# In the last stage of a four-block model kernel, one VectorE operation scales and adds the routed product

## What was changed

ScalarE's scaling of the routed product and POOL's addition of `shared` are removed. VectorE does both in one `scalar_tensor_tensor`, right before its own addition of the half in bank 4 or 5, and for that waits for the routed product itself. The semaphore between POOL and VectorE goes.

```diff
@@ POOL
-            def add_shared(b, tile, u):
-
-                pool.wait_ge(S["routed_done"], tile + 1)
-                wait(pool, "r_done", b.down0)
-                pool.tensor_tensor(rb[u][:, :].unsqueeze(1), rb[u][:, :].unsqueeze(1),
-                                   shared[:, bass.ds(tile, 1), :], ALU.add).then_inc(S["both_done"], 1)
...
-                    if b.moe:
-                        with pool.Fori(0, NT // 2) as p:
-                            for u in range(2):
-                                add_shared(b, 2 * p + u, u)
@@ ScalarE
                 def down_pair(b, p, previous):
 
-                    for u in range(2):
-                        tile = 2 * p + u
-                        if b.moe:
-
-                            if u == 0:
-                                wait(act, "route_done", 1)
-                            act.wait_ge(S["route_mm"], tile + 1)
-                            wait(act, "r2_done", tile - 1)
-                            act.activation(rb[u][:, :], bank[6 + u][:, :], ACT.Copy,
-                                           scale=route[:, bass.ds(tile, 1)]).then_inc(S["routed_done"], 1)
                     if previous is not None:
@@ VectorE
                     if i >= 2 or first:
                         u = i % 2
                         tile = 2 * p + u
+                        dve.wait_ge(S["route_mm"], tile + 1)
+                        dve.scalar_tensor_tensor(out=rb[u][:, :].unsqueeze(1), in0=bank[6 + u][:, :].unsqueeze(1),
+                                                 scalar=route[:, bass.ds(tile, 1)], in1=shared[:, bass.ds(tile, 1), :],
+                                                 op0=ALU.mult, op1=ALU.add).then_inc(S["routed_done"], 1)
                         dve.wait_ge(S["down_mm"], b.down0 + tile + 1)
-                        dve.wait_ge(S["both_done"], tile + 1)
+                        dve.wait_ge(S["routed_done"], tile + 1)
                         dve.tensor_tensor(rb[u][:, :], bank[4 + u][:, :], rb[u][:, :], ALU.add
                                           ).then_inc(S["r_done"], 1)
```

More of the change, by code:

```diff
@@ L346, in build_program @@
         gate_mm up_mm act_done h_done split_hi split_lo down_mm r_done
-        mixhl_hi mixhl_lo gateT_mm gateT_done logits_mm route_done route_mm routed_done rstd_done both_done r2_done ht_done x_added out_done out_sent0 out_sent1""".split()
+        mixhl_hi mixhl_lo gateT_mm gateT_done logits_mm route_done route_mm routed_done rstd_done r2_done ht_done x_added out_done out_sent0 out_sent1""".split()
     S = {n: nc.alloc_semaphore(n) for n in names}
```

## The computation

```python
logits = jnp.einsum('bsh,he->bse', hidden_states, gate_w)
routing_weights, selected_experts = jax.lax.top_k(logits, K)          # K = 2
h = jax.nn.relu(jnp.einsum('bsh,hi->bsi', hidden_states, up_w)) ** 2  # 1024 wide
shared_out = jnp.einsum('bsi,ih->bsh', h, down_w)
x_latent = jnp.einsum('bsh,hl->bsl', hidden_states, fc1_w)
expert_out = jnp.einsum('bsl,lm->bsm', x_latent, expert_w)
moe_out = expert_out * jnp.sum(routing_weights, axis=-1, keepdims=True)
routed_out = jnp.einsum('bsl,lh->bsh', moe_out, fc2_w)
return _layernorm(shared_out + routed_out, ln_gamma, ln_beta)
...
x = _layernorm(x + _L1_ffn_ref(x, ...), axis=-1)
```

## Baseline

| | before |
|---|---|
| time, median of three runs | 742.14 us (740.81 to 742.97) |
| profiled execution: its time, its span | 743.91 us, 742.0 us |
| PE busy | 699.5 us (94%) |
| VectorE (DVE) busy | 422.2 us (57%) |
| ScalarE (ACT) busy | 297.1 us (40%) |
| POOL busy | 343.6 us (46%) |
| the chain that ended last | PE 77%, DVE 13%, DMA 4%, issue 3%, ACT 2%, POOL 1% |
| granted TensorE clock, mean | 0.991 |

### One profiled run, no edit

One profiled execution on the slowest core, in us unless ns is written; L12 is line 12 of the kernel. 1 busy time (PEld: TensorE's weight loads), 2 busy tenths in 40 slices (PEclk: granted clock), 3 DMA queues, 4 the chain that ended last, 5 costly groups with the idle time before them and its releaser, 6 DMA issues.

```text
span 742.0 us, 8611 instructions
## 1 busy us (share of the span) xinstructions
PE 699.5 (94%) x3118; PEld 555.6 (75%) x3118; DVE 422.2 (57%) x770; ACT 297.1 (40%) x499; POOL 343.6 (46%) x279
## 2 busy tenths in 40 slices
PE   1899899999999999999999999999999999999990
PEld 1768645777888888888888888888888887888870
DVE  5566543799579443443447399343446765343497
ACT  1324416764333452443543442352544355403323
POOL 2110044884488668474661186678443104601521
PEclk9999999999999999999999999999999999999996
DMA  6699102000010131110210110130022002201002
GB/s 214 222 276 222 59 1 85 1 1 1 28 57 30 57 95 34 43 58 30 85 57 29 37 49 28 58 100 29 28 65 64 0 1 64 80 0 29 0 29 85
DMA packets 16089, 45.16 MB, mean 61 GB/s; under 512 B 2096, under 2 KB 2352, under 8 KB 15024
## 3 DMA queue, kind: packets, MB, share of 16 engines
q1 hardware_dynamic: 15184, 38.32, 15.5%
q0 software_dynamic: 864, 6.29, 4.1%
HBM read 42.51 MB, written 2.10 MB: 60 GB/s over the span
## 4 chain that ended last, share of the span: by engine, by line
PE 77%; DVE 13%; DMA 4%; issue 3%; ACT 2%; POOL 1%; SPq 0%; ACTq 0%; POOLq 0%; DVEq 0%
PE bank L1648 22%; PE bank L1650 22%; PE bank L1649 22%; PE bank L1732 4%; DMA raw<-in_w_in 3%; PE bank L1670 2%; DVE acc L1244 1%; DMA xres<-in_x 1%; DVE wd_lo L1396 1%; DVE rest L1425 1%; DVE stat L1154 1%; PE bank L1757 1%; PE bank L1657 1%; DVE rb L1577 1%; PE bank L1783 1%
## 5 line engine op out<-in xcount | busy, mean ns | idle before, releaser
L1648 PE MATMUL bank<-xT_hi,up_hi 128*128 128x512 f32 x390 | 153.9, 394 | 5.3 <-DVE xT_lo L1192 2.1
L495 POOL TENSOR_TENSOR up_lo<-raw,up_hi 128x1024 fp32r<-128x1024 f32 (+1 forms) x37 | 80.0, 2168 | 169.9 <-ACT up_hi L713 169.9
L1650 PE MATMUL bank<-xT_hi,up_lo 128*128 128x512 f32 x390 | 152.5, 391 | 0.0
L1649 PE MATMUL bank<-xT_lo,up_hi 128*128 128x512 f32 x390 | 152.5, 391 | 0.0
L615 POOL TENSOR_TENSOR h_lo<-hT,h_hi 128x1024 fp32r<-128x1024 f32 (+3 forms) x46 | 86.6, 1905 | 75.0 <-ACT h_hi L713 75.0
L1648 PE MATMUL bank<-wd_hi,h_hi 128*128 128x512 f32 x264 | 103.8, 393 | 1.1 <-DVE rb L1577 1.0
L1649 PE MATMUL bank<-wd_lo,h_hi 128*128 128x512 f32 x264 | 102.8, 389 | 0.0
L1650 PE MATMUL bank<-wd_hi,h_lo 128*128 128x512 f32 x264 | 102.8, 389 | 0.0
L1648 PEld LDWEIGHTS bank<-xT_hi,up_hi 128*128 128x128 f32 x390 | 73.7, 189 | 22.8 <-issue 3.8
L1650 PEld LDWEIGHTS bank<-xT_hi,up_lo 128*128 128x128 f32 x390 | 73.6, 189 | 15.6
L1649 PEld LDWEIGHTS bank<-xT_lo,up_hi 128*128 128x128 f32 x390 | 73.7, 189 | 15.0
(11 more groups left out here) (224 smaller groups left out, 1317.7 us busy)
## 6 DMA issues: line engine op xcount, KB each, us to landing
raw<-in_up_M SPq DMA_DIRECT2D x14, 512.0 KB, 3.3
wps<-in_wp POOLq DMA_DIRECT2D x6, 1024.0 KB, 11.2
raw<-in_up_F SPq DMA_DIRECT2D x11, 512.0 KB, 3.2
raw<-in_down_M SPq DMA_DIRECT2D x6, 512.0 KB, 3.5
raw<-in_w_in SPq DMA_DIRECT2D x5, 512.0 KB, 7.6
raw<-in_down_F SPq DMA_DIRECT2D x5, 512.0 KB, 3.6
raw<-in_up_E SPq DMA_DIRECT2D x10, 256.0 KB, 2.9
xres<-in_x SPq DMA_DIRECT2D x4, 512.0 KB, 7.6
```

Source lines behind the costliest of these rows:

```text
L495: pool.tensor_tensor(dst, src, hi.bitcast(F32), ALU.subtract).then_inc(S[f"w_lo{slot}"], 1)
L1648: pe.matmul(out, s_hi, m_hi, start=first, stop=False, skip_group_check=onto)
L1649: pe.matmul(out, s_hi, m_lo, start=False, stop=False, skip_group_check=onto)
L1650: return pe.matmul(out, s_lo, m_hi, start=False, stop=last, skip_group_check=onto)
```

## Forecast, written ahead of the run

VectorE, together with what it waits for, was taken to bound the touched stage; 3.75 us lost less 1.75 gained adds 2.0 us, from 742.14 to 744.1 us, range 742.7 to 745.3.

## On the chip

New time over old: 1.0027, so close to no change.

| | before | after |
|---|---|---|
| time, median of seven runs each | 742.29 us (740.81 to 743.77) | 744.2 us (743.81 to 745.04) |
| profiled execution: its time, its span | 743.91 us, 742.0 us | 744.06 us, 742.3 us |
| busy in the last 52 us: VectorE, POOL, ScalarE | 36.35, 15.33, 13.89 us | 40.83, 4.76, 7.77 us |
| the stage: last `hT` to the end of the span | 51.20 us | 53.23 us |

The ratio after to before is 1.0027, with a 95% interval of 1.0016 to 1.0039. The change makes the kernel slower by a quarter of a per cent, about 2 us.

The account below looks back on a forecast made before the run.

Parts of the forecast that it names:

- the two terms: In the touched stage: 1.75 us gained at its first pair of tiles, 3.75 us lost in the three later pairs.
- The gain at the head: First pair: VectorE's second addition starts near 698.35 instead of 700.09, no longer waiting for POOL; 1.75 us gained.
- The loss in the later pairs: Three later pairs: one more VectorE operation per tile, 4.7 us less idle times 0.74 and about 0.2; 3.75 us lost.
- The hand-over from the new operation to the addition: On VectorE, each tile: 0.04 us between the new operation's end and the dependent addition's start.
- the relief of POOL and ScalarE saves nothing: With the change, POOL and ScalarE have less to do, but neither then ends a wait; nothing saved.
- The way to a clear loss: New operation reads PSUM and addresses by loop register: some 0.15 us more each, near 745.1 us; slower by over 0.3%: 0.37.

## Afterwards

### Why the prediction was right

The prediction was 744.1 us, 2.0 above before, and the time is 744.2 us. The range and the sum held, and so did each of the two terms, one of them with some luck. The times below are taken from the start of the stage, which is the last tile of hidden features that VectorE writes before the additions; from there to the end it is 51.20 us before and 53.23 after. The main cause of the slowdown: each of the six later token tiles now has one more operation of 0.73 us in VectorE's own chain, where before almost all of it ran on ScalarE and POOL beside VectorE; the three later pairs cost 3.79 us more, and the first pair gives back only 1.76.

**The gain at the head, forecast 1.75 us, measured 1.76.** Before, VectorE's second addition started 9.29 us into the stage, because POOL was still busy; now it starts at 7.53, when TensorE's matmuls end. With the new operation in the first pair alone, the stage took 49.40 us in place of 51.20.

**The loss in the later pairs, forecast 3.75 us, measured 3.79.** In these pairs POOL's result had been late by no more than 0.39, 0.19 and 0.16 us, so there was little idle time to fill; the forecast was 0.79 us for each of six tiles, less this idle time and some overlap. With the new operation in the later pairs alone, the stage took 55.17 us, 3.97 more than before, and the kernel 746.98 us (ratio 1.0046, interval 1.002 to 1.0071). The parts of the term were a little off. The hand-over from the new operation to the addition that needs it is not 0.04 us but 0.11 (703.84 + 0.73 = 704.57, the addition starts at 704.68). In exchange, the new operation begins some 0.09 us before the statistics ahead of it end (703.25 + 0.68 = 703.93) on every tile, not only at the start of a pair. The step between the two additions of a pair grew from 1.34 us (709.13 - 707.79) to 2.18 (706.86 - 704.68), by 0.84 where 0.79 was forecast. The first tile of a pair costs 0.75, from the start of the last statistics to its addition (704.68 - 703.25 = 1.43, before 707.79 - 706.72 less 0.39 idle = 0.68).

By these parts the loss is 3 x (0.84 + 0.75) - 0.74 = 4.03 us, 0.28 more than forecast, and the run with the new operation in the later pairs alone bears that out with 3.97. The change itself lost only 3.79: before it, VectorE stood idle for 0.23 us at 723.50, ahead of the third pair's last operation and for nothing that the profile shows, and after it the like operation (at 722.39) has no such idle time; with the new operation in the later pairs alone there was 0.21 again. Why it is gone is open. That the term came out within 0.04 us of the forecast is therefore luck; within 0.3 us it is not.

**That the relief of POOL and ScalarE saves nothing: right for the later pairs, too short for the first.** After the change neither engine ends a wait of VectorE in the later pairs. At the head, however, the relief of POOL is the gain itself. POOL has 4.75 us of subtractions and 2.53 us of additions there. With the subtractions first, as before, VectorE waits for the additions. With the additions first, the second addition on VectorE started at 7.53 us, but then one of VectorE's small operations in SBUF was held up by the subtractions (2.34 us in place of 0.17), and the stage was 51.70 us, no better than 51.20. With one subtraction held back further, another small operation was held up (2.35 us in place of 0.15), and it was 51.73. Of the kernels that were run, those with the early start of the second addition kept its gain only where the additions were off POOL.

**The way to a clear loss did not come.** The fear was that reading PSUM and a loop register for the address would cost 0.15 us more on each tile. The new operation takes 0.738 us on average, less than the 0.746 of the one taken as its model.

**Not in the prediction: TensorE gets a new wait.** It waits 2.16 us for VectorE to empty a PSUM bank. That looks like the loss, as its size is near 2.03 us; with the new operation in the later pairs alone, too, TensorE's waits (1.59 and 2.17 us) are together near the loss of 3.97. But they are not the cause: with six banks for the routed products TensorE came to the shared matmuls of the seventh tile 1.5 us earlier (26.82 us into the stage in place of 28.35), and the stage took 53.03 us beside 53.23. After the change VectorE has no wait in front of its additions in the three later pairs; it sets the pace, and TensorE follows.

### What to carry to other kernels

Moving work to the engine that sets the pace cost its full duration here (0.75 to 0.84 us a tile, for an operation of 0.73), less the idle time that stood ahead of it; read that idle time stretch by stretch, since the first pair had 7.27 us of it in front of its first addition, and the later pairs 0.16 to 0.39. The best of the kernels measured by its stage uses the fused operation only where the engine waits anyway, in the first pair (49.40 us of stage in place of 51.20), though its total time was not told apart from before's. And where a change is worth a quarter of a per cent, compare the stage from a shared event: two spans that differ by 0.3 us held stages that differ by 2.03.

### What the runs showed of the hardware that was not expected

A VectorE operation with its inputs in SBUF can be held up by a POOL operation on SBUF, even one on two elements a partition. With POOL's subtractions put next to VectorE's norm, a `tensor_scalar` of 128x2 took 2.34 us in place of 0.17, and a `tensor_tensor` of 128x2 with both inputs in SBUF 2.35 us in place of 0.15, each until POOL's subtraction of 128x1024 ended. POOL was held up in turn: its subtraction took 2.83 us in place of 2.40 when it began during a VectorE operation with two inputs in SBUF. Operations of VectorE with one input in PSUM, and the statistics, kept their 0.69 us beside POOL. The Trainium skill, page "SBUF — State Buffer", section "Who interferes with whom", says that VectorE and GpSimd share a pair of SBUF ports, taken for a whole instruction by whichever comes first, and that among the VectorE instructions concerned are `tensor_scalar` in its two-port modes and, against a GpSimd instruction that reads SBUF, those with two SBUF inputs. These rows agree with it in which operations were held up, in both directions, and for VectorE's in until when (701.01 beside 700.99 us, 701.33 beside 701.32); in which mode the `tensor_scalar` ran, no run shows.

TensorE's granted clock fell after its wait of 2.16 us in the kernel after the change, from the level of 2.4 GHz to that of 1.2. In the stretch from 714 to 718 us the windows give it as 0.76 on average, in the next as 0.82, and for 717 to 719 us alone as 0.50. Single matmuls start 0.42 to 0.43 us apart from 716.14 us on, in place of 0.23. In the kernel with the new operation in the later pairs alone TensorE waited as long (2.17 us, and 1.59 some 10 us before), and the granted clock stayed at 1.00 from 704 to 728 us. So the length of the wait does not decide it alone, and what does is not shown here. The columns are the stretch, its length, the busy time of PE, PEld, DVE, ACT and POOL with counts, the granted clock, the DMA share and GB/s, first after the change, then with the new operation in the later pairs alone:

```profile
714.00:718.00 4.00, 2.67 (x8) 2.14 (x9) 3.76 (x6) 0.00 (x0) 0.00 (x0) 0.76 0.28 106
718.00:722.00 4.00, 4.00 (x16) 3.23 (x15) 3.63 (x17) 0.00 (x0) 0.00 (x0) 0.82 0.01 2
```
```profile
716.00:720.00 4.00, 3.17 (x14) 2.65 (x15) 3.72 (x7) 0.00 (x0) 0.00 (x0) 1.00 0.16 60
```

The fall is not seen to cost anything here, as VectorE sets the pace of the stage: its busy time in the two stretches after the change is 3.76 and 3.63 of 4 us, and no addition of the later pairs waits for TensorE.

In the seven profiled executions the differences outside the stage come from the first 95 us. The attention's first matmul on value weights started between 89.08 and 94.99 us in the seven profiles, and from there to the last `hT` all seven took 599.69 to 599.78 us.
